# Twelve unread products at the end of TensorE's program in six stages of a decoder

### Which function is being tuned?

```python
def _layernorm(x, axis=-1, eps=1e-05):
    m = jnp.mean(x, axis=axis, keepdims=True)
    v = jnp.var(x, axis=axis, keepdims=True)
    return (x - m) / jnp.sqrt(v + eps)

# for each sublayer f (attention, cross-attention, feed-forward) of the four layers
x = _layernorm(x + f(x))
```

### What does the change do?

A method `unread` of `Body` issues twelve products of the constant identity (128x128, stationary) with 256 columns of another constant, into the two accumulator banks in turn. It first waits until the last fill of the last batch has been emptied. Nothing reads what the products write. It is called once in each of the six stages, as the last thing in TensorE's program.

```diff
+    def unread(self, pe):
+
+        self.acc.wait_emptied(pe, B - 1, self.acc.fills - 1)
+        for k in range(12):
+            self.nc.tensor.matmul(self.acc.bank(k)[:, 0:S], self.pg.c("ident"), self.pg.c("window"), start=True, stop=True)
...
                 batches(pe, head, tail)
+                body.unread(pe)
...
                 batches_apart(pe, head, tail, finish)
+                body.unread(pe)
...
                 batches(pe, head, tail)
+                body.unread(pe)
...
                     body.project_out(pe, i, oT, wo, y_bank, KD)
+                body.unread(pe)
```

### What does the profiler show before the change?

The page is one execution under the profiler, slowest core; times in us unless marked ns, Lnnn a source line. Parts: engine busy times, 40 slices in busy tenths (PEclk is TensorE's granted clock), DMA queues, the critical chain, the costliest instruction groups (busy, mean ns, idle before and its releaser), DMA issues. The chain is left out here.

```text
span 2048.4 us, 24636 instructions
## 1 busy us (share of the span) xinstructions
PE 1601.3 (78%) x8584; PEld 1082.2 (53%) x8584; DVE 1019.6 (50%) x2519; ACT 495.2 (24%) x1038; POOL 538.3 (26%) x442
## 2 busy tenths in 40 slices
PE   4865478986887589699987859999588789888474
PEld 3644245654654356456655646655356456655353
DVE  4779573454447423356652436723147454545234
ACT  1111031312103122145542324420133210111021
POOL 4556134210002301111101221000363044334332
PEclk8667698996878689899998988999858699988687
DMA  6151503310014200200002000000200200000232
GB/s 257 21 205 44 221 1 127 102 64 16 0 47 204 73 29 24 72 3 1 1 1 97 0 16 1 2 1 0 108 0 2 87 16 1 0 0 0 86 106 90
DMA packets 42314, 108.94 MB, mean 53 GB/s; under 512 B 20369, under 2 KB 31969, under 8 KB 39585
## 3 DMA queue, kind: packets, MB, share of 16 engines
q1 hardware_dynamic: 34672, 71.80, 9.7%
q0 software_dynamic: 6704, 20.29, 2.9%
q10 hardware_dynamic: 832, 15.47, 1.8%
HBM read 78.09 MB, written 29.46 MB: 53 GB/s over the span
## 5 line engine op out<-in xcount | busy, mean ns | idle before, releaser
L899 PE MATMUL bank<-weights 32*128 32x512 f32 (+2 forms) x512 | 158.1, 610 | 11.1 <-DVE s_nmax L983 8.5
L964 ACT ACTIVATE weights<-bank 128x512 f32<-128x512 f32 (+2 forms) x256 | 122.0, 523 | 178.9 <-DVE bank L996 95.6
L912 PE MATMUL bank<-s_qm,weights 32*128 32x256 f32 (+2 forms) x1024 | 149.4, 389 | 8.1 <-ACT weights L964 7.9
L453 PE MATMUL bank<-weights,s_oT 128*128 128x256 f32 x384 | 101.9, 424 | 34.9 <-ACT s_oT L3804 15.7
L103 POOL TENSOR_TENSOR s_norm_root_t<-s_norm_root_t,const 128x2 f32<-128x2 f32 x36 | 27.2, 755 | 372.9 <-DVE s_norm_root_t L389 372.9
L669 POOL TENSOR_TENSOR s_probs<-s_probs,s_sums 128x512 f32<-128x512 f32 x64 | 66.5, 1050 | 209.7 <-DVE s_sums L688 209.7
L3517 PE MATMUL bank<-s_xT,weights 128*96 128x256 f32 x512 | 119.0, 387 | 0.7 <-ACT s_xT L444 0.7
L912 PEld LDWEIGHTS bank<-s_qm,weights 32*128 32x128 f32 x1024 | 106.2, 203 | 19.1 <-ACT weights L964 12.6
L980 DVE TENSOR_REDUCE s_nmax<-bank 128x2 f32<-128x512 f32 x128 | 82.5, 687 | 65.1 <-PE bank L899 64.0
L3479 POOL TENSOR_TENSOR s_rotated<-s_rotated,s_crossed 96x512 f32<-96x512 f32 x64 | 81.1, 1267 | 114.4 <-DVE s_crossed L3662 114.4
L453 PEld LDWEIGHTS bank<-weights,s_oT 128*128 128x128 f32 x384 | 78.9, 210 | 56.7 <-ACT s_oT L3804 17.9
(11 more groups left out here) (335 smaller groups left out, 3414.1 us busy)
## 6 DMA issues: line engine op xcount, KB each, us to landing
weights<-in_weights_dram SPq DMA_DIRECT2D x1, 8350.5 KB, 22.6
weights<-in_weights_dram SPq DMA_DIRECT2D x1, 7351.5 KB, 20.1
weights<-in_raw_dram SPq DMA_DIRECT2D x1, 6656.0 KB, 25.3
weights<-in_raw_dram ACTq DMA_DIRECT2D x1, 6144.0 KB, 22.2
weights<-s_slots SPq DMA_DIRECT2D x46, 129.0 KB, 3.2
s_slots<-s_zero POOLq DMA_DIRECT2D x2, 2944.0 KB, 16.9
weights<-in_weights_dram SPq DMA_DIRECT2D x1, 5046.5 KB, 15.7
weights<-in_weights_dram SPq DMA_DIRECT2D x1, 4819.0 KB, 15.2
```

Source lines behind the costliest of these rows:

```text
L453: last = self.nc.tensor.matmul(y[:, t, :], xT[:, k, t * P:(t + 1) * P], w[:, k, :], start=(k == 0), stop=(k == chunks - 1))
L899: self.nc.tensor.matmul(bank[:, 0:2 * keys], self.qT[r:r + 32, p, Q, qt * P:(qt + 1) * P], self.kblk[r:r + 32, p, Q, :, (qt + 1) * P - key ...
L912: last = self.nc.tensor.matmul(bank[:, at:at + hi - lo], self.kone[r:r + 32, p, Q, s, kt * P:(kt + 1) * P], self.qm[r:r + 32, z % 2, s, lo ...
L964: self.nc.scalar.activation(self.probs[:, u % self.RING, 0:width], self.st_banks[u % len(self.st_banks)][:, 0:width], ACT.Exp).then_inc(se ...
```

### What were the times without the change?

| | |
|---|---|
| time, median of 3 runs | 2054.46 us (2050.4 to 2055.29) |
| time of the profiled execution | 2050.31 us |
| its span | 2048.4 us |
| mean granted TensorE clock | 0.843 of full speed |
| TensorE matmul busy | 1601.3 us (78%), 8584 records |
| TensorE weight load busy | 1082.2 us (53%) |
| VectorE busy | 1019.6 us (50%) |
| ScalarE busy | 495.2 us (24%) |
| GpSimd busy | 538.3 us (26%) |

### Did it help?

New time over old: 0.9968, so close to no change.

With the twelve products in six stages the kernel takes 2046.62 us (median of 11 runs, 2035.93 to 2052.35) against 2054.46 us before (11 runs, 2048.29 to 2060.73). The ratio is 0.9968, with a 95% interval of 0.9953 to 0.9982: faster by about 0.3%. The profiled execution took 2046.68 us with a span of 2044.9 us, 3.5 us less than the profiled one of before.

What follows compares the result with a forecast made beforehand. VectorE, not TensorE, was taken to end the stages, with the next ones starting at a lowered clock. Shorter heads less barrier delays summed to -6.4 us against 2054.46 before: 2048 us, between 2040 and 2057.

Steps and rivals of the forecast that it cites:

- stages 2, 5 and 11: Heads up to the routing logits: some 4.5 us shorter each; net -2.5, -2.5 and -1.8 us after barrier and slot clearing.
- the end of stage 0: Products take 7 to 10 us, pass VectorE's end by 3 to 6; stage 1's keys and values return 3: +1.2 us.
- the start of stage 8: ScalarE begins the stage, TensorE waits and cools again, so only the delay remains: +1.7 us.
- The delay: Added products end after VectorE and move the barrier: some 1.7 us in stages 1, 4, 7 and 10, about 0.6 in stage 3.
- the start of stage 4: Twelve records of keys and values take 2.6 us at full clock where half clock takes 5.5: net -2.5 us.
- the clearing of the slots: Stages 2, 5 and 11: clearing by DMA ends not far ahead of the scatter and may keep part of the gain.

Runs made afterwards that it cites:

- second comparison: The whole change again, twelve products in six stages, against the kernel before: 2049.97 us against 2051.84, ratio 0.9997.

### Why the prediction held, and where it didn't

The prediction was 2048 us; the kernel took 2046.62, and 2049.97 in a second comparison. It rested on an account of six stage ends: the products delay the barrier a little, and the next stage starts at full TensorE clock, so that its head (from its first instruction to its first attention score, or to the first scatter of rows) gets shorter. That account came to -6.4 us, and the trace has -6.6. That the two sums agree is in part luck, as mis-sized terms cancelled: stages 2, 5 and 11 together brought 2.8 us less than forecast, the end of stage 0 brought 2.6 us more, and the start of stage 8 lost 0.5 us less.

**The main cause.** Before, TensorE stood idle for 5 to 6 us at five of the six stage ends (12 us at the sixth, stage 7's), from its last product over VectorE's layer norm and the barrier. At four of the five the granted clock fell from full (1.00) to half (0.50) in that time; at the end of stage 0 it was at half already. All five next stages began slow. With twelve unread products in the gap, the five gaps shrank to 1.0 to 1.2 us, the clock was full across the barrier, and the heads of five stages became 12.9 us shorter (2.4 to 2.6 us each), while the barriers came 6.3 us later. Delaying the barriers by 0.83 us each without any product left every head as it was, to 0.02 us. Eight products, which end before VectorE and delay no barrier, still made the heads 7.5 us shorter. Within one execution, with products at the end of stages 1, 4 and 10 alone, the heads of stages 2, 5 and 11 became 7.3 us shorter and those of stages 1 and 4 stayed as they were. So it is the work of TensorE in the gap that shortens the head behind it. The Trainium skill (TensorE: Matmul & The Clock Gate, section "HAM oscillation — how this bites in real kernels") describes the same thing for waits inside a loop: an idle wait between bursts sends the clock back to half, and every burst starts slow. The trace of before agrees: over 4.95 us of idle at the end of stage 1 the clock fell from 1.00 to 0.50, and the 32 narrow records of stage 2 took 7.00 us, against 5.76 with the products.

**The gain in the routed stages was forecast too large.** Stages 2, 5 and 11 begin with four blocks of 128-column products and 32 narrow ones, which give the logits that route the tokens. The prediction let the full clock last to these logits and took 4.5 us off each of the three heads, less 1.7 for the barrier. It lasted only part of the way: in stage 2 the clock fell about 1.4 us into the 32 narrow records, and they took 5.76 us, not the 3.8 which eight one-column records in 0.95 us had suggested. Each of these heads gained 2.4 to 2.6 us.

**The delay was forecast too large.** 1.7 us at the barrier of stages 1, 4, 7 and 10 became 1.2. The products start in the shadow of the last real product and end 1.46 us after VectorE in stage 1, not 1.7; and the next stage began 1.00 us after them, where it had begun 1.24 us after VectorE. In stage 3 the forecast of 0.6 became 0.25.

**Stage 0 was forecast as a small loss and is a gain.** The prediction took 7 to 10 us for products that start at half clock, and +1.2 us net. They took 6.07 us, because the clock rose 1.4 us after they began: the barrier came 1.25 us later, and the head of stage 1 gained 2.63. Net -1.4 us. In all five traces with products at this place the clock rose 1.2 to 2.5 us after they began.

**Stages 3 and 7 came nearly as forecast.** -2.4 us where -2.5 was forecast at the start of stage 4. Stage 8, whose TensorE begins only 7.10 us into it, behind squares on ScalarE and a step on VectorE, got the delay alone at its start, 1.2 us where 1.7 was forecast. What the forecast left out is that the stage as a whole then took 1.9 us less, at a higher granted clock (0.97, before 0.95); it was shorter in all four traces with twelve or more products ahead of it than in the five others, for a reason that wasn't tested.

**The forecast that the clearing of the slots may keep part of the gain** (0.3 to 1.0 us a stage, as the scatter waits for the DMA transfer that clears them) held in part: in the first trace the transfer kept 0.1 us in stage 2 and nothing in stages 5 and 11. In a second trace of the same kernel the scatter of stage 2 waited for it 1.5 us longer, and the head gained 0.9 us in place of 2.4.

**What the prediction left out** is the spread between executions of one program. Two traces of the kernel with the change differ by 5.9 us in stage 3 alone, with the same instructions, at granted clocks of 0.74 and 0.78. In the first pair of traces the long bodies between heads and stage ends took 3 us back, so that the span fell by 3.5 us and not by 6.6. The runs of the changed kernel reach from 2035.93 to 2056.80 us, those of before from 2044.05 to 2060.73. A net of 3 to 7 us is less than that spread, and one comparison found 0.9968 and a second 0.9997. The mechanism is shown by the traces; its size in the time is known only to lie between nothing and about 0.3% (the two intervals reach from 0.9953 to 1.0012). The Trainium skill (the same page, section "What's actually happening") says that the number of slow products at a start differs from run to run of one kernel. The traces here agree: the 24 added records at the end of stage 0, which start at half clock, took 6.07 us in one execution and 6.58 us in another, and the head of stage 1 behind them gained 2.63 us in the one and 1.50 in the other.

**What stays open.** Delaying the barriers alone cost 17 us where the boundaries explain 5; in its trace stage 6 ran at a granted clock of 0.90 instead of 0.95 and took 11 us longer. With eight products, where no barrier moved, stage 6 also took 6.4 us longer. Whether a shift of a stage's start makes such a draw more likely wasn't tried.

### What carries over to other kernels?

Where TensorE idles for several us at a barrier and the next stage starts with a chain of its products, unread products in the gap can keep its clock up; size them to end no later than the engine that sets the barrier, as everything beyond is paid in full (twice the products: 31 us more delay, 1.7 us more gain). Eight products, which hid behind VectorE entirely, netted about as much as twelve (ratios 0.9971 and 0.9968). Where the next stage doesn't start on TensorE, they bought nothing at its start: the boundary to stage 8 came 1.2 us later, and what the stage won back further on is unexplained. Before believing a gain of some tenths of a per cent, trace the same program twice.

### What did the runs show of the hardware beyond what was expected?

The clock fell while TensorE was busy. At the start of stage 2 with twelve products it was 1.00 from 318 to 320 us, 0.65 from 320 to 322 and 0.50 from 322 to 324, with TensorE busy for 2.00 us of each of the last two. Its last wait, of 0.69 us, had ended at 319.21. What came before was a gap of 1.00 us at the barrier, 16 transposes with short waits, and nine-column products that are mostly weight loads (2.00 us of load in each window). Doubling the products moved that fall back, and the narrow records took 4.80 us. With eight of them the fall came already within the transposes in stages 2 and 11, but later than with twelve in stage 5.

The same 725 records of stage 3 took between 128.5 and 135.8 us over all traces, with the other engines' busy time unchanged to 0.2 us; the granted clock over it went from 0.80 to 0.74. Of these, 135.75 and 129.89 us came from one and the same kernel, and 128.5 and 130.1 us from another.
